# The attention step of a perceiver layer: key, value and maximum work assigned to the key tiles by a written table

## The diff under test

- The order of key-side uses is written out per tile, with a "P" where the products of earlier tiles are placed. V0 to V6 now reach to tile 10, K00 and K01 are at tiles 4 and 5, K02 at 8, K03 at 11, F at 11, and K10 to K13 with M at 12.
- Products: as before those of tiles t-2 and t-1 at each odd t; those of tile 11 now in tile 12, and those of tile 12 behind the first scores of the next batch.
- The split of a context: of batch b+2 in tiles 1 to 4 of step b (before: of b+3 in tiles 5 to 8).
- The ternary parts of w_proj: parts 0 to 5 in step 29 and 6 to 9 in step 30 (before, all ten in step 29), with w_proj loaded to another place, and the order of the weights' transposes in the tail changed with it.

```diff
--- before.py
+++ after.py
@@ -52,31 +52,31 @@
 SC = 3
 
 
-def spread(few, many):
-
-    out = []
-    for n, m in enumerate(many):
-        if n * len(few) // len(many) != (n - 1) * len(few) // len(many):
-            out.append(few[n * len(few) // len(many)])
-        out.append(m)
-    return out
-
-
-def key_side_order():
-    k = [("K", o, g) for o in range(NC) for g in range(NG)]
-    v = [("V", u) for u in range((KT + 1) // 2)]
-    maxima = []
-    for h in range(2):
-        maxima += [("B", p, g) for p in range(4 * h, 4 * h + 4) for g in range(NG - 1)] + [("R", h)]
-    early, after = 2, 4
-    last = k[-after:]
-    others = v[early:early + 2] + [("F",)] + v[early + 2:] + k[:-after]
-    return v[:early] + spread(others, maxima) + last[:2] + [("M",)] + last[2:]
-
-
-USES = key_side_order()
+STEPS = (
+    "V0", "B00 V1 B01 B02 P B10", "V2 B11 B12 B20", "P B21 B22 B30", "V3 B31 K00 B32 R0", "K01 P", "B40 V4 B41",
+    "B42 P B50 B51", "B52 K02 B60", "B61 P B62", "V5 B70 V6 B71", "B72 P R1 K03 F", "K10 M K11 K12 P K13")
+
+
+def read_steps():
+
+
+
+    uses, slots, ahead = [], [], []
+    for step in STEPS:
+        words = step.split()
+        ahead.append(words.index("P") if "P" in words else 0)
+        slots.append([])
+        for word in words:
+            if word != "P":
+                slots[-1].append(len(uses))
+                uses.append((word[0],) + tuple(int(d) for d in word[1:]))
+    return uses, slots, ahead
+
+
+USES, SLOTS, AHEAD = read_steps()
+DUE = {t: range(max(t - 2, 0), t) for t in range(1, KT, 2)}
+DUE[KT - 1] = range(KT - 2, KT - 1)
 COUNT = {k: sum(u[0] == k for u in USES) for k in "KVBRMF"}
-COST = {"F": 0.1, "K": 1.28, "V": 1.3, "B": 0.45, "R": 0.4, "M": 0.3}
 
 
 def numbered(uses):
@@ -121,27 +121,12 @@
     return max(i for i in range(2 * KT) if i % SC == j), 1
 
 
-def in_slots():
-
-    body = range(len(NUMBERED))
-    whole = sum(COST[NUMBERED[n][0]] for n in body)
-    slots = [[] for _ in range(KT)]
-    done = 0.0
-    for n in body:
-        slots[min(KT - 1, int(done / whole * KT))].append(n)
-        done += COST[NUMBERED[n][0]]
-    return slots
-
-
-SLOTS = in_slots()
-
-FIRST_SPLITS = {0: 0, 1: 1, 2: 2, 3: 3}
-SPLITS = {5: 0, 6: 1, 7: 2, 8: 3}
-
-
-PREPARED = {(NB - 3, 0): [(1, 0)], (NB - 3, 1): [(1, 1), (1, 2)], (NB - 3, 2): [(1, 3)], (NB - 3, 4): [(1, 4)],
-            (NB - 3, 5): [(1, 5)], (NB - 3, 6): [(1, 6)], (NB - 3, 8): [(1, 7)], (NB - 3, 9): [(1, 8)],
-            (NB - 3, 10): [(1, 9)]}
+SPLITS = {1: 0, 2: 1, 3: 2, 4: 3}
+
+
+PREPARED = {(NB - 3, 0): [(1, 0)], (NB - 3, 1): [(1, 1), (1, 2)], (NB - 3, 4): [(1, 3)], (NB - 3, 6): [(1, 4)],
+            (NB - 3, 10): [(1, 5)],
+            (NB - 2, 0): [(1, 6)], (NB - 2, 4): [(1, 7)], (NB - 2, 6): [(1, 8)], (NB - 2, 8): [(1, 9)]}
 
 
 class Batch:
@@ -265,7 +250,7 @@
         hid1 = split0[:, 0:NHC * GTOK].rearrange("p (h k) -> p h k", h=NHC)
         third = 2 * NC * HID
         natural = [split0[:, 0:NHC * D].rearrange("p (r n) -> p r n", n=D),
-                   ctx_w[:, third:third + NC * HID].rearrange("p (r n) -> p r n", n=HID)]
+                   ctx_w[:, 0:NC * HID].rearrange("p (r n) -> p r n", n=HID)]
         low = split0[0:16, NHC * D:NHC * D + HID + 17]
         low_v = ctx_w[0:16, third + NC * HID:third + NC * HID + D]
         prep = natural, low[:, 0:HID], low_v, low[:, HID:HID + 16], low[:, HID + 16:HID + 17]
@@ -654,12 +639,13 @@
                 for n in range(3, NB - 2):
                     load_ctx(fixed(n + 2))
                     load_rows(fixed(n))
-                sp.wait_ge(ctx_split, NB * NG)
+                sp.wait_ge(ctx_split, (NB - 1) * NG)
                 sp.dma_start(nat[1], w["w_proj"].rearrange("(r p) n -> p r n", p=P)).then_inc(nat_in[1], 16)
-                sp.dma_start(low_v, w["v"]).then_inc(low_in, 16)
                 sp.dma_start(wo[:], w["w_o"].rearrange("(c p) n -> p c n", p=P)).then_inc(first_in, 16)
                 sp.dma_start(cols[:], w["cols"]).then_inc(first_in, 16)
                 load_rows(fixed(NB - 2))
+                sp.wait_ge(ctx_split, NB * NG)
+                sp.dma_start(low_v, w["v"]).then_inc(low_in, 16)
                 sp.wait_ge(in_ring["V"], (NB - 1) * COUNT["V"])
                 sp.dma_start(nat[0], w["w_fc"].rearrange("(r p) n -> p r n", p=P)).then_inc(nat_in[0], 16)
                 for dst, name in ((low_u, "u_T"), (fast, "fast_b"), (gate, "gate")):
@@ -743,10 +729,8 @@
                         if q is not None:
                             for n in SLOTS[t]:
                                 key_use(q, r, n)
-                        if b.back == 0 and t in FIRST_SPLITS:
-                            split(r, FIRST_SPLITS[t])
-                        if b.n + 3 < NB and t in SPLITS:
-                            split(fixed(b.n + 3), SPLITS[t])
+                        if r is not None and t in SPLITS:
+                            split(r, SPLITS[t])
 
                 for n in range(len(NUMBERED)):
                     key_use(fixed(0), fixed(1), n)
@@ -1000,19 +984,17 @@
                         if q is None and t == 3:
                             low_rank()
                         scores(b, t)
+                        if t == 0 and prev is not None:
+                            products(prev, KT - 1)
                         uses = SLOTS[t] if q is not None else []
-                        first = (len(uses) + 1) // 2
-                        for n in uses[:first]:
+                        for n in uses[:AHEAD[t]]:
                             key_use(q, r, n)
-                        if t % 2:
-                            for before in range(max(t - 2, 0), t):
-                                products(b, before)
+                        for before in DUE.get(t, ()):
+                            products(b, before)
                         if t == 2 and q is None:
                             spread_totals(prev, ring[3])
-                        for n in uses[first:]:
+                        for n in uses[AHEAD[t]:]:
                             key_use(q, r, n)
-                    for before in (KT - 2, KT - 1):
-                        products(b, before)
 
                 for n in range(len(NUMBERED)):
                     key_use(fixed(0), fixed(1), n)
@@ -1022,6 +1004,7 @@
                     step(fixed(n - 1) if n else None, fixed(n), fixed(n + 1), fixed(n + 2))
                 step(fixed(NB - 3), fixed(NB - 2), fixed(NB - 1), None)
                 step(fixed(NB - 2), fixed(NB - 1), None, None)
+                products(fixed(NB - 1), KT - 1)
                 spread_totals(fixed(NB - 1), sc[0])
 
 
@@ -1287,11 +1270,10 @@
                 def keep_turned(b):
                     act.wait_ge(w_turned, b + 1)
                     if b < 4:
-                        k, i = b // 2, b % 2
+                        act.copy(wfp[:, 2 * b:2 * b + 2, :], in_two(turning(b))).then_inc(w_kept, 1)
+                    else:
+                        k, i = (b - 4) // 2, b % 2
                         act.copy(wfc[:, k, 512 * i:512 * i + 512], turning(b)[:, :]).then_inc(w_kept, 1)
-                    else:
-                        h = 2 * (b - 4)
-                        act.copy(wfp[:, h:h + 2, :], in_two(turning(b))).then_inc(w_kept, 1)
 
                 def entry(s, g):
                     if (s, g) == (0, 0):
@@ -1670,18 +1652,18 @@
                         pe.wait_ge(w_kept, b - 1)
                     bank = turning(b)
                     if b < 4:
-                        k, i = b // 2, b % 2
+                        for h in range(2):
+                            for o in range(NC):
+                                at = P * (2 * b + h)
+                                last = pe.transpose(bank[:, D * h + P * o:D * h + P * o + P],
+                                                    natural[1][:, o, at:at + P], ident[:])
+                    else:
+                        k, i = (b - 4) // 2, b % 2
                         pe.matmul(bank[:, :], low_v[:, P * k:P * k + P], mix[:, 512 * i:512 * i + 512],
                                   start=True, stop=False, skip_group_check=True)
                         for h in range(4):
                             last = pe.matmul(bank[:, P * h:P * h + P], natural[0][:, 4 * i + h, P * k:P * k + P], ident[:],
                                              start=False, stop=(h == 3), skip_group_check=True)
-                    else:
-                        for h in range(2):
-                            for o in range(NC):
-                                at = P * (2 * (b - 4) + h)
-                                last = pe.transpose(bank[:, D * h + P * o:D * h + P * o + P],
-                                                    natural[1][:, o, at:at + P], ident[:])
                     last.then_inc(w_turned, 1)
 
                 def entry(s, g):
```

## The program it belongs to

```python
def reference(x, ctx_1024, ...):
    # x (32, 64, 256), ctx (32, 1601, 256)
    q = split_heads(layernorm(x) @ W_Q + b_Q); k = split_heads(ctx @ W_K + b_K); v = split_heads(ctx @ W_V + b_V)
    weights = softmax(q @ k.T / sqrt(16))                      # 16 heads, 64 x 1601
    x = x + (weights @ v) @ W_O + b_O
    x = x + rwkv_block(layernorm(x))                           # time mix with a scan, channel mix
    x = x + ffn(layernorm(x))    # ternary w_fc (1024, 256) and w_proj (256, 1024), low rank term gate*u*fast_b*v
    return x
```

## Where the time went without the edit

| | |
|---|---|
| time, median of 3 (lowest to highest) | 1634.34 us (1633.53 to 1636.67) |
| the profiled execution: its own time, and its span | 1633.72 us, 1631.9 us |
| PE, DVE, ACT, POOL busy | 95%, 64%, 59%, 17% of the span |
| attention steps, stretch 400 to 800 us | PE busy 395.67 of 400 us, DVE 260.92, ACT 263.97, granted clock 1.00 |
| end of attention and entry of the tail, 1260 to 1320 us | PE busy 35.18 of 60 us (3.77, 10.00, 8.64, 2.16, 2.23 and 8.38 in its six stretches of 10 us) |

### Its profile

The page is one execution under the profiler, slowest core; times in us unless marked ns, Lnnn a source line. Parts: engine busy times, 40 slices in busy tenths (PEclk is TensorE's granted clock), DMA queues, the critical chain, the costliest instruction groups (busy, mean ns, idle before and its releaser), DMA issues. The chain is left out here.

```text
span 1631.9 us, 54151 instructions
## 1 busy us (share of the span) xinstructions
PE 1543.6 (95%) x23612; PEld 1145.6 (70%) x23612; DVE 1050.5 (64%) x2162; ACT 966.0 (59%) x1713; POOL 284.4 (17%) x229
## 2 busy tenths in 40 slices
PE   5989999999999999999999999999998689999997
PEld 3557777777776777777776767777666478888886
DVE  5476566666666666666666666666787656666651
ACT  3456666666666666666666666666655345455442
POOL 4441111112221111111122111111100201111100
PEclk9989999999999999999999999999999789999999
DMA  6434444444444444444444443444430200000000
GB/s 208 135 117 114 115 118 120 113 116 111 138 108 105 106 115 115 118 117 118 112 119 132 106 106 106 114 120 118 110 89 19 78 1 7 7 7 7 7 7 13
DMA packets 84251, 150.70 MB, mean 92 GB/s; under 512 B 41744, under 2 KB 50208, under 8 KB 84016
## 3 DMA queue, kind: packets, MB, share of 16 engines
q1 hardware_dynamic: 82896, 146.65, 33.9%
q10 hardware_dynamic: 1120, 0.59, 0.1%
HBM read 64.29 MB, written 4.19 MB: 42 GB/s over the span
## 5 line engine op out<-in xcount | busy, mean ns | idle before, releaser
L779 DVE TENSOR_REDUCE mx<-ring 128x1 f32<-128x512 f32 x768 | 487.7, 684 | 224.7 <-PE ring L934 224.4
L741 ACT ACTIVATE PR<-sc 128x512 f32<-128x512 f32 (+1 forms) x832 | 451.3, 598 | 77.8 <-PE sc L962 73.7
L962 PEld LDWEIGHTS sc<-QS,KS 128*128 128x128 f16 (+1 forms) x3328 | 216.9, 99 | 61.9 <-ACT PR L741 2.9
L962 PE MATMUL sc<-QS,KS 128*128 128x128 f16 (+1 forms) x3328 | 255.5, 220 | 2.4 <-ACT PR L741 1.5
L934 PE MATMUL ring<-KS,QS 96*128 96x512 f16 x768 | 251.5, 383 | 4.3 <-DVE mx L779 4.2
L978 PE MATMUL out_ps<-PR,V 128*32 128x64 f32 x13312 | 251.6, 221 | 3.2 <-issue 0.2
L198 DVE SCALAR_TENSOR_TENSOR Kl<-ring,bk_c,Kh 128x512 f16<-128x512 f32 x240 | 152.2, 634 | 155.8 <-ACT Kh L193 155.7
L978 PEld LDWEIGHTS out_ps<-PR,V 128*32 128x32 f32 x13312 | 205.0, 110 | 63.4 <-ACT PR L741 34.8
L205 ACT COPY V<-ring 128x512 f32<-128x512 f32 (+1 forms) x217 | 120.6, 556 | 194.5 <-PE ring L186 194.5
L193 ACT ACTIVATE Kh<-ring,bk_c 128x512 f16<-128x512 f32 x240 | 143.1, 596 | 150.6 <-PE ring L171 145.4
L678 POOL TENSOR_TENSOR split<-ctx_w,split 128x1024 f16<-128x1024 f32 (+1 forms) x60 | 102.8, 1713 | 436.6 <-ACT split L704 427.4
(11 more groups left out here) (206 smaller groups left out, 2129.3 us busy)
## 6 DMA issues: line engine op xcount, KB each, us to landing
ctx_w<-in_ctx_T SPq DMA_DIRECT2D x32, 1601.0 KB, 7.5
KS<-Kh SPq DMA_DIRECT2D x512, 100.1 KB, 2.2
KS<-Kl SPq DMA_DIRECT2D x256, 100.1 KB, 2.2
QS<-q_rows SPq DMA_DIRECT2D x192, 16.0 KB, 1.9
xN<-in_x SPq DMA_DIRECT2D x4, 512.0 KB, 10.5
out_dram<-res SPq DMA_DIRECT2D x8, 256.0 KB, 2.2
q_rows<-qh SPq DMA_DIRECT2D x2, 512.0 KB, 3.0
q_rows<-ql SPq DMA_DIRECT2D x2, 512.0 KB, 4.0
```

Source lines behind the costliest of these rows:

```text
L741: act.activation(PR[p_buf(b, t)][0:m, 512 * (j % 2):512 * (j % 2) + 512], sc[j % SC][0:m, :], ACT.Exp).then_inc(exped, 1)
L779: dve.tensor_reduce(mx[:, p, g:g + 1], bank[:, :], AX.X, ALU.max).then_inc(out_ring["B"], 1)
L962: last = pe.matmul(sc[j % SC][0:r, P * i:P * i + P], KS[b.par][:, p, P * t:P * t + r], QS[b.n % 3][:, p, :], start=True, stop=True)
```

## A guess before measuring

The prediction took TensorE as the bound, at 37.35 us an attention step. From 1634.3 us it took 32 for the steps and 3 for step 29, and added 1 for early K00: 1600 us, range 1589 to 1618.

## On the chip

The edit saved 0.67% of the run time.

| kernel | time, median (us) | ratio to before, 95% interval |
|---|---|---|
| before | 1635.5 | |
| after | 1624.3 (1622.3 to 1626.8) | 0.9933 (0.9914 to 0.9953) |

A forecast was written before the change was run, and what follows sets the result against it.

The forecast's parts named there:

- The gain of a usual step, 1.0 to 1.1 us: Attention steps: both recurring TensorE waits removed, less a further visit to the products; about 32 us over 30 steps.
- The next scores ahead of the last products remove the wait of 0.5 us: End of each step: products of tiles 11 and 12 wait for their exponential; next batch's scores placed ahead remove about 0.5 us.
- A further visit to the products costs perhaps 0.1 us: Each attention step: TensorE going to the products once more was put at perhaps 0.1 us.
- VectorE's maxima no longer hold K10 back: K10 behind R1 in each step: maxima spread between V and K uses let VectorE empty banks in time; about 0.5 us.
- Step 29 wins 3 us: Step 29, 41.0 us with the ternary work: half of that work moves to step 30, and about 3 us come back.
- K00 comes early in the first steps, 1 us given back: First steps: K00 comes two tiles earlier, behind a fresh context load; 1 us was added to the time for it.
- The tail I leave as it is: Tail, behind the attention steps: taken as unchanged, with no term in the sum.
- The rival named, ScalarE late in tiles 1 to 4 through the splits,: Tiles 1 to 4: exponentials or bank release late, each step 0.5 us more, program about 1650 us; chance of slower 0.05.

## Looking back

### Why the prediction was wrong: the products' move won nothing, and two costs outside the usual step were not in the sum

The forecast was 1600 us, 34 less than before; measured were 11 less. The direction and the bound (TensorE, step by step) were right.

- **Main cause: what the new order of keys, values and maxima wins, 0.96 us in each of 28 steps or 27 us, is given back in three places.** The move of the last products behind the next scores takes back 0.24 us in each step, 6.8 us. The tail's new order of transposes makes the end 9.9 us longer. Stops of TensorE for its own instructions make single steps 7.6 us longer in the profiled execution (1.1 to 3.4 in those of four other kernels whose load of the context runs at the same place of a step). Together with 2.9 us won up to the end of step 0 and 3.0 in steps 29 and 30, this makes the 8 us between the two profiled executions. With the last products and the tail's order both put back, and only the new order of keys, values and maxima (with its splits) kept, the kernel takes 1607.0 us, 27 us less than before.
- **The gain of a usual step, 1.0 to 1.1 us: too large already as a sum.** Its terms were 0.5 us for the wait at the last products, 0.5 for the wait of the key use K10 behind R1, the last maxima, and 0.1 for a further visit to the products; they make 0.9. Measured were 0.7.
- **"The next scores ahead of the last products remove the wait of 0.5 us": this step failed.** In the kernel before, that move alone makes it slower, 1639.6 us (ratio 1.0029, 1.0018 to 1.0040), because the next scores wait for the same exponentials, whose banks they need: 0.4 us of waits stand there in place of 0.5, and the second visit to the products costs 0.24. In the kernel after, taking the move back makes it faster, 1612.5 against 1624.3 us. What removes the wait is the key order: in after the keys K10 to K12 stand between tile 12's scores and the products, and with the products put back no wait returns.
- **"A further visit to the products costs perhaps 0.1 us": too small.** Putting the products back in one visit shortens the usual step from 36.64 to 36.40 us, so the visit costs 0.24. The step as a whole took off about 1.3 us of waits (0.52 at the last products, 0.47 behind R1, 0.16 and 0.12 at two other maxima) and paid 0.54: the visit (0.24), M (the maxima turned into rows of QS) among keys and no longer among products (0.22), and F (the softmax totals) ahead of scores (0.08).
- **"VectorE's maxima no longer hold K10 back": right.** From R1's first matmul to the next use 0.14 us pass, where it was 0.60.
- **"Step 29 wins 3 us": nearly right.** The 3 us came on top of a usual step's gain, 4 in all, and 3.3 were measured (41.0 to 37.7). Step 30, counted with a usual step's gain, took 0.3 us more (30.7 against 30.4): it now has part of the ternary work.
- **"K00 comes early in the first steps, 1 us given back": not seen.** Step 0 is 0.5 us shorter, and step 1 takes its usual 36.64 us once the context's load is moved away.
- **"The tail I leave as it is": this step failed, by 9 to 10 us.** The diff put the w_fc transposes, which TensorE takes 2.1 us each for (4.0 at the lower clock), behind the time mix's projections, and ScalarE's copies of them stand in its program ahead of an exponential and a tanh of the time mix. A lead of 17.0 us at the keys' copy is 7.6 us 23 us later. With the order alone put back the kernel takes 1614.2 us (ratio 0.9879), and keeps its whole lead in the tail. The longer stretch at the lower clock there (34.1 us against 23.9) came and went with the order, and is part of its cost; how large a part no run separates.
- **Not thought of: TensorE stops for its own instructions.** Six stops of 0.4 to 2.0 us, and 7.6 us in all with the lower clock behind the longest. A packet of 256 instructions leaves 0.7 us (median) after TensorE has passed the end of the block before; beside or just behind the context's load (263 GB/s over 6 us) it left 3.2 to 4.1 us after it. In the order after, TensorE needs the next block within 4.5 to 5.8 us there, and stops. With the load held back to 26 us into the step, the kernel takes 1617.4 us (ratio 0.9899), and each of steps 1 to 28 36.64 us. That load and instructions collide is shown; how the delayed packet is held up inside the DMA is not.
- **The rival named, ScalarE late in tiles 1 to 4 through the splits,** did not come: no matmul waits for ScalarE in the usual step.
- **Step 31 shows a loss of which less than half counts.** TensorE ran 10 us of it at half clock in after, and its last scores are 22.3 us behind its first, where before they were 16.8. But VectorE's selection follows its last ternary part without a gap (1247.97 + 0.62, then 1248.50), so VectorE ends that step. The lead of after went from 17.1 us at the selection ahead of the step to 14.8 us at the one behind it, and was back at 17.0 at the keys' copy, where the first four transposes of the new order are the shorter ones of w_proj (two of them take 1.04 us, one of w_fc 2.1).

### What to carry to other kernels

Before work is moved past another piece to hide a wait, look at what that piece waits for: if its buffer is freed by the same instruction, the wait only changes its name. A diff that reorders several stages has to be costed in each, above all where an engine with a program in fixed order copies something not yet needed ahead of something that is. And where TensorE runs without gaps on many small matmuls, its instructions are a stream of their own, of which the large loads should be kept clear.

### What the runs showed of the hardware

- Where TensorE was held at the end of a block of 256 instructions, it went on 1.2 to 1.6 us after a 16,384-byte packet had landed (1.2 to 1.5 in the six stops of after). At the usual 36.64 us a step it passes a block in 6.95 us (median), and in 4.4 us at the shortest; six of the 153 block ends of steps 1 to 28 of after held it for over 0.3 us.
- A stop of 1.97 us in a stretch that was otherwise full was followed by 3.4 us at 1.2 GHz; that step took 3.7 us more than usual, of which the clock has some 1.7. No such stretch followed the stops of 0.4 to 1.2 us in after, nor one of 1.82 us in the kernel with the products put back.
- Going from another matmul to the products (32-column operands, float32) costs about 0.09 us (0.53 us for eight scores ahead of them, 0.45 ahead of maxima or values), and leaving them about 0.15 (0.59 us for 32 products, 1.03 for 64, each to the next start). Which property of the operands makes it is not shown.
- SyncE took 0.6 us to issue each load of 100 KB of key rows (24 of them in a step, and six query loads), so that the context's load behind them was issued 15 to 17 us into a step in after.
